# Summing the ungated attention weights of two key tiles by an accumulating DMA

## The edit

In each head group the ungated halves of tiles 3 and 4, and of tiles 9 and 10, are added by a DMA that GpSimd issues just before it gates the second of them: the buffer of the first tile gets the sum. The gated halves of these four tiles are applied alone (256 columns), and after the second tile the summed half is applied once (256 columns), with the second tile's stationary. Only the row that comes from the column of ones is read of the ungated half, so any tile's stationary will do. The ring buffers are laid out as [2, heads, queries] in place of [heads, 2 x queries], so that the half that is added is one contiguous run of 4 KB in each partition. ScalarE waits for one tile more before it overwrites the buffer of a first tile. The rest of the diff makes the table of DVE's tiles more general and changes nothing in what runs.

```diff
--- before.py
+++ after.py
@@ -349,6 +349,7 @@
 
     DVE_TILES = ((2, 5), (8, 11))
     SHOW = (1, 7)
+    FIRSTS = (3, 9)
 
     NEXT = {0: (0,), 1: (1, 2), 2: (3,), 3: (4,), 4: (5, 6), 5: (7,)}
     AFTER = {6: (0,), 7: (1,), 8: (2,), 9: (3,), 10: (4, 5), 11: (6,), 12: (7,)}
@@ -409,7 +410,9 @@
     SCALE = DH ** -0.5
     VW = H * (DH + 1) + 24
     SLOTS = G * KT
-    MINE = C.DVE_TILES[0] + C.DVE_TILES[1]
+    MINE = sum(C.DVE_TILES, ())
+    FIRSTS = C.FIRSTS
+    SHOWS = len(C.SHOW)
     N_DVE, N_POOL = len(MINE), KT - len(MINE)
     QUARTER, KHALF = PK // 4, PK // 2
 
@@ -449,7 +452,7 @@
         x1_nat = s.sb("x1_nat", [P, QT, D])
         x1_T = s.sb("x1_T", [P, SQ])
         q_f = x1_T
-        weights = [s.sb(f"weights{r}", [P, HG, 2 * SQ]) for r in range(RING)]
+        weights = [s.sb(f"weights{r}", [P, 2, HG, SQ]) for r in range(RING)]
         top4 = s.sb("top4", [P, HG * QT, 4])
         top = s.sb("top", [P, HG * QT])
         top_part = [s.sb(f"top_part{n}", [HG * QT, P], BF16) for n in range(3)]
@@ -493,6 +496,7 @@
         exp_ready = s.sem("exp_ready")
         gate_shown = s.sem("gate_shown")
         gated_dve, gated_pool = s.sem("gated_dve"), s.sem("gated_pool")
+        summed = [s.sem(f"summed{k}") for k in range(len(FIRSTS))]
         applied = s.sem("applied")
         o_copied = s.sem("o_copied")
         inv_made = s.sem("inv_made")
@@ -757,6 +761,17 @@
                 pool.wait_ge(k_cut, b * 2 + (half + 1))
                 pool.tensor_tensor(k_part[2][:, keys], k_f[:, keys], k_part[1][:, keys], ALU.subtract).then_inc(k_split, 1)
 
+            def add_sums(b, g, t, u):
+
+                n = b * SLOTS + (g * KT + t)
+                pool.wait_ge(exp_ready, n * 2 + 6)
+                if t in MINE:
+                    pool.wait_ge(gated_dve, by_dve(b, g, t))
+                else:
+                    pool.wait_ge(gated_pool, by_pool(b, g, t))
+                pool.dma_start(ring(u, g, t)[:, 1, :, :], ring(u, g, t + 1)[:, 1, :, :], accum_op=ALU.add)\
+                    .then_inc(summed[FIRSTS.index(t)], 16)
+
             def add_bo(b):
                 pool.wait_ge(x1_loaded, b * 16 + 16)
                 pool.tensor_tensor(x1_nat[:, :, :], x1_nat[:, :, :], bo_sb[:, :].unsqueeze(1).to_broadcast([P, QT, D]), ALU.add)\
@@ -775,9 +790,13 @@
                 number = front_number[b]
                 for g, t, n in walk(b):
                     if t not in MINE:
+                        if t - 2 in FIRSTS and t - 1 in MINE:
+                            add_sums(b, g, t - 2, u)
                         pool.wait_ge(exp_ready, n * 2 + 4)
                         w = ring(u, g, t)
-                        pool.tensor_tensor(w[:, :, 0:SQ], w[:, :, SQ:],
+                        if t - 1 in FIRSTS:
+                            add_sums(b, g, t - 1, u)
+                        pool.tensor_tensor(w[:, 0, :, :], w[:, 1, :, :],
                                            gate_T[:, t, :].unsqueeze(1).to_broadcast([P, HG, SQ]), ALU.mult)\
                             .then_inc(gated_pool, 1)
                     if (g, t) == (3, 0):
@@ -881,8 +900,11 @@
             def show_gate(b, g, pair):
 
                 act.wait_ge(gated_dve, by_dve(b, g, C.DVE_TILES[pair][0] - 1))
-                lo, hi = C.DVE_TILES[pair]
-                act.activation(ps_g[:, :, :], gate_T[:, lo:hi + 1:hi - lo, :], ACT.Copy).then_inc(gate_shown, 1)
+                lo, hi = C.DVE_TILES[pair][0], C.DVE_TILES[pair][-1]
+                if lo == hi:
+                    act.activation(ps_g[:, 0, :], gate_T[:, lo, :], ACT.Copy).then_inc(gate_shown, 1)
+                else:
+                    act.activation(ps_g[:, :, :], gate_T[:, lo:hi + 1:hi - lo, :], ACT.Copy).then_inc(gate_shown, 1)
 
             def prologue():
                 act.sem_inc(exp_ready, 2)
@@ -911,10 +933,11 @@
                         earlier = side_number[b - 1]["sum2"] if g == 0 else side.get(f"sum{(g - 2) % G}")
                         copy_sums(n - 1, earlier)
                     w = ring(u, g, t)
-                    act.wait_ge(applied, n + 1)
+                    held = n >= RING and (n - RING) % KT in FIRSTS
+                    act.wait_ge(applied, n + (2 if held else 1))
                     for e in range(2):
                         act.wait_ge(s_ready, n * 2 + (e + 1))
-                        act.activation(w[:, 2 * e:2 * e + 2, SQ:], ps_s[e][:, :].rearrange("p (h q) -> p h q", h=2),
+                        act.activation(w[:, 1, 2 * e:2 * e + 2, :], ps_s[e][:, :].rearrange("p (h q) -> p h q", h=2),
                                        ACT.Exp).then_inc(exp_ready, 1)
                     if t in C.SHOW:
                         if g == 0:
@@ -1101,10 +1124,11 @@
                             residual(J, b - 1)
                     if t - 1 in MINE:
                         dve.wait_ge(exp_ready, n * 2 + 2)
-                        dve.wait_ge(gate_shown, (b * G + g) * 2 + (t > C.SHOW[1]) + 1)
+                        shown = next(k for k, tiles in enumerate(C.DVE_TILES) if t - 1 in tiles)
+                        dve.wait_ge(gate_shown, (b * G + g) * SHOWS + shown + 1)
                         w = ring(u, g, t - 1)
-                        dve.tensor_tensor(w[:, :, 0:SQ], w[:, :, SQ:],
-                                          ps_g[:, MINE.index(t - 1) % 2, :].unsqueeze(1).to_broadcast([P, HG, SQ]), ALU.mult)\
+                        dve.tensor_tensor(w[:, 0, :, :], w[:, 1, :, :],
+                                          ps_g[:, C.DVE_TILES[shown].index(t - 1), :].unsqueeze(1).to_broadcast([P, HG, SQ]), ALU.mult)\
                            .then_inc(gated_dve, 1)
                     for step in steps[1:]:
                         sweep(*step)
@@ -1163,11 +1187,24 @@
                     pe.wait_ge(gated_pool, by_pool(b, g, t))
                 if t == 0:
                     pe.wait_ge(o_copied, b * G + (g + 1))
+                if t - 1 in FIRSTS:
+                    pe.wait_ge(summed[FIRSTS.index(t - 1)], 16 * (b * G + g + 1))
                 for j in range(HG):
                     h = HG * g + j
                     place = NP * (j % 2) + j // 2
-                    last = pe.matmul(ps_o[32 * j:32 * j + 32, :], values[u][:, t, (DH + 1) * h:(DH + 1) * h + 32],
-                                     ring(u, g, t)[:, place, :], start=(t == 0), stop=(t == KT - 1))
+                    stationary = values[u][:, t, (DH + 1) * h:(DH + 1) * h + 32]
+                    if t in FIRSTS or t - 1 in FIRSTS:
+                        last = pe.matmul(ps_o[32 * j:32 * j + 32, 0:SQ], stationary, ring(u, g, t)[:, 0, place, :],
+                                         start=(t == 0), stop=(t == KT - 1))
+                    else:
+                        last = pe.matmul(ps_o[32 * j:32 * j + 32, :], stationary, ring(u, g, t)[:, :, place, :],
+                                         start=(t == 0), stop=(t == KT - 1))
+                if t - 1 in FIRSTS:
+                    for j in range(HG):
+                        h = HG * g + j
+                        place = NP * (j % 2) + j // 2
+                        last = pe.matmul(ps_o[32 * j:32 * j + 32, SQ:], values[u][:, t, (DH + 1) * h:(DH + 1) * h + 32],
+                                         ring(u, g, t - 1)[:, 1, place, :], start=False, stop=(t == KT - 1))
                 last.then_inc(applied, 1)
 
             def job(J, name, b, u, c=None):
```

## The computation

```python
logits = einsum('bhqd,bhkd->bhqk', q, k) / sqrt(dh) + (1 - mask) * -1e9
attn = softmax(logits, axis=-1)            # normalized over all keys, ungated
attn = attn * group_prob[:, None, :, :]    # then gated, by query and key
out = einsum('bhqk,bhkd->bhqd', attn, v)
```

## Baseline

| | before |
|---|---|
| time, median of 3 (lowest to highest) | 2224.04 us (2214.43 to 2225.07) |
| the profiled execution: time, span | 2217.75 us, 2216.2 us |
| TensorE busy | 2012.0 us (91%) |
| DVE busy | 1728.3 us (78%) |
| GpSimd busy | 1515.6 us (68%) |
| ScalarE busy | 1399.2 us (63%) |
| granted clock of TensorE, mean | 0.959 |

### Profiler output for the unedited kernel

The page is one execution under the profiler, slowest core; times in us unless marked ns, Lnnn a source line. Parts: engine busy times, 40 slices in busy tenths (PEclk is TensorE's granted clock), DMA queues, the critical chain, the costliest instruction groups (busy, mean ns, idle before and its releaser), DMA issues. The chain is left out here.

```text
span 2216.2 us, 44218 instructions
## 1 busy us (share of the span) xinstructions
PE 2012.0 (91%) x15930; PEld 791.8 (36%) x15930; DVE 1728.3 (78%) x3045; ACT 1399.2 (63%) x2578; POOL 1515.6 (68%) x724
## 2 busy tenths in 40 slices
PE   7569999999999999999999999999999999599998
PEld 4332332323233333323232333232333232167776
DVE  6536878787878787978787878787878888288886
ACT  3123777777677777676767676767676766444443
POOL 0213989898889797979798988888888889500000
PEclk8656999999999999999999999999999999899999
DMA  1222323232323232323232323232323220200000
GB/s 56 78 68 73 86 62 88 73 77 71 80 70 81 67 82 66 82 67 80 68 80 68 80 70 77 70 80 70 81 82 70 76 56 7 58 15 10 19 9 10
DMA packets 108656, 142.05 MB, mean 64 GB/s; under 512 B 19064, under 2 KB 84906, under 8 KB 108458
## 3 DMA queue, kind: packets, MB, share of 16 engines
q1 hardware_dynamic: 84020, 76.01, 14.4%
q10 hardware_dynamic: 23158, 59.19, 9.0%
q0 software_dynamic: 1280, 4.20, 0.5%
HBM read 76.75 MB, written 6.29 MB: 37 GB/s over the span
## 5 line engine op out<-in xcount | busy, mean ns | idle before, releaser
L780 POOL TENSOR_TENSOR x_weights<-x_weights,x_gate_T 128x1024 f32<-128x1024 f32 x576 | 1350.9, 2371 | 301.6 <-ACT x_weights L917 301.0
L967 DVE TENSOR_REDUCE x_top<-x_ps_r 128x2 f32<-128x800 f32 (+1 forms) x1024 | 994.7, 988 | 318.1 <-PE x_ps_r L1136 308.0
L917 ACT ACTIVATE x_weights<-x_ps_s 128x512 f32<-128x512 f32 x1664 | 903.7, 596 | 429.9 <-PE x_ps_s L1152 421.0
L1169 PE MATMUL x_ps_o<-x_weights,x_values 128*32 128x512 f32 x6656 | 887.0, 605 | 22.1 <-ACT x_o_sb L875 21.8
L1136 PE MATMUL x_ps_r<-x_k_aug,x_q_aug 57*128 57x400 bf16 (+1 forms) x2048 | 362.8, 339 | 4.8 <-DMA x_k_aug<-x_row_bf 3.4
L1152 PE MATMUL x_ps_s<-x_q_aug,x_k_aug 60*128 60x256 bf16 x3328 | 326.0, 274 | 23.9 <-ACT x_weights L917 10.1
L1106 DVE TENSOR_TENSOR x_weights<-x_weights,x_ps_g 128x1024 f32<-128x1024 f32 x256 | 309.8, 1210 | 16.6 <-ACT x_weights L917 16.6
L1152 PEld LDWEIGHTS x_ps_s<-x_q_aug,x_k_aug 60*128 60x128 bf16 x3328 | 110.4, 95 | 592.7 <-ACT x_weights L917 429.1
L1169 PEld LDWEIGHTS x_ps_o<-x_weights,x_values 128*32 128x32 f32 x6656 | 133.1, 108 | 209.8 <-issue 134.6
L1445 POOL DMA_DIRECT2D out_dram<-moe_res x8 | 6.1, 758 | 286.2 <-DVE moe_res L1666 286.2
L1136 PEld LDWEIGHTS x_ps_r<-x_k_aug,x_q_aug 57*128 57x128 bf16 x2048 | 102.4, 94 | 205.1 <-DVE x_top L967 113.0
(11 more groups left out here) (186 smaller groups left out, 1546.6 us busy)
## 6 DMA issues: line engine op xcount, KB each, us to landing
x_k_aug<-x_k_part SPq DMA_DIRECT2D x896, 52.0 KB
x_nat<-in_mask_BxSxS_ik_dram ACTq DMA_DIRECT2D x16, 1601.0 KB, 8.9
x_nat<-in_fside_BxSxS_dram ACTq DMA_DIRECT2D x16, 1601.0 KB, 9.4
x_ctx_nat<-in_ctx_dram SPq DMA_DIRECT2D x16, 768.0 KB
x_q_aug<-x_q_part SPq DMA_DIRECT2D x224, 32.0 KB
x_q_aug<-x_top_part SPq DMA_DIRECT2D x192, 2.0 KB
wav_xin<-in_x_dram SPq DMA_DIRECT2D x8, 256.0 KB, 2.9
x_dram<-wav_x POOLq DMA_DIRECT2D x8, 256.0 KB, 2.5
```

Of the source, the lines that this page charges most:

```text
L780: pool.tensor_tensor(w[:, :, 0:SQ], w[:, :, SQ:], gate_T[:, t, :].unsqueeze(1).to_broadcast([P, HG, SQ]), ALU.mult)\
L917: act.activation(w[:, 2 * e:2 * e + 2, SQ:], ps_s[e][:, :].rearrange("p (h q) -> p h q", h=2), ACT.Exp).then_inc(exp_ready, 1)
L967: dve.tensor_reduce(top4[:, :, :].rearrange("p (e i) h -> p e i h", e=2)[:, :, j * QT + qt, part], bank_pair(m)[:, :, 0:PART[part]], AX_X, ...
L1169: last = pe.matmul(ps_o[32 * j:32 * j + 32, :], values[u][:, t, (DH + 1) * h:(DH + 1) * h + 32], ring(u, g, t)[:, place, :], start=(t == 0 ...
```

## Expected

TensorE was taken to bound the kernel where the change acts. From 2224 us, less 68 for weighted sums, plus 10 for starts and weight loads and 18 for GpSimd, came 2184; the prediction was 2186 us, range 2150 to 2262.

## Measured

Run time went up by 7.1%.

The changed kernel takes 2381.18 us (median of 4, 2373.74 to 2388.97) and the kernel before 2224.56 us in the same runs: a ratio of 1.0713, 95% interval 1.066 to 1.0765, slower by 157 us. The profiled execution has a span of 2383.9 us at a mean granted clock of 0.922.

What follows compares the result with a forecast made beforehand.

Steps and rivals of the forecast that it cites:

- saving of 58 us on TensorE: Weighted sums in the cross pass: 68 us at most saved, less 10 us for starts and weight loads, leaves 58 us.
- 18 us for GpSimd: Issuing 128 accumulating transfers on GpSimd: some of its delays reach TensorE, charged as 18 us, an estimate.
- A sum has about 6.4 us, so it is mostly in time: Landing of the summed half: weights apply four slots after scores, leaving about 6.4 us against about 5 with the issue.
- up to one slot behind: GpSimd gating nine tiles of 2.37 us per head group: it lags at most one slot, 2.0 us.
- 85% busy: GpSimd over the cross pass: its load before the change, said to rise to about 92% with 99 us of issues.
- The 95%: GpSimd's load in a cross pass made shorter by the change, from 85% before it.
- The landing time: Each 512 KB accumulating transfer: 3.8 us in proportion to other transfers, about 5 us with the issue.
- All on TensorE's path: Cross pass, TensorE busy 375.6 of 400 us: the whole 58 us saved there was to shorten the kernel.
- The strongest way to the other side: Accumulation at half rate lands in 8 us or more, TensorE waits twice per head group: 2330 us worst; slower 0.27.

## Review

### Why the prediction was wrong

The prediction was 2186 us, from a saving of 58 us on TensorE less 18 us for GpSimd. The kernel takes 2381 us, 157 more than before and outside even the 2330 us that was named as the worst.

**The main cause.** One of the eight transfers of a batch element lands too late: the sum of tiles 9 and 10 in the second head group. TensorE stands for 7.6 to 8.2 us in 14 batch elements and 4.8 in one, 115 us, and what it does just after runs at the lower clock. With this one pair put back in its old form the kernel took 2260.7 us beside 2217.4 for the kernel before, so the pair makes 157 - 43 = 114 us. Two things add up there. GpSimd issues the transfer only 2.4 us before TensorE wants it, and the transfer lands after 10.1 us (medians), behind a gate load of 1601 KB that was issued 2 us earlier. The wait falls into one slot, the time of one key tile of one head group, and this slot was 8.9 us longer than before. With the load issued after the sum had landed, it was 5.1 us longer; with a GpSimd job of 2.1 us moved behind the issue as well, 1.8 us. Neither kernel came back to the time of before (2323.4 and 2316.0 us): in the first most of the excess is still in this slot, and in the second TensorE waited in a later slot for the keys, now made later (31.7 us in all).

**"A sum has about 6.4 us, so it is mostly in time" failed, and the trace of before showed it.** This step put nothing into the sum for a late transfer. Its figure supposed that GpSimd issues when the exponentials are there. It is that way in the first head group, where the second tile is applied 7.7 us after the issue. In the second one GpSimd also makes the next batch element's keys and queries. Timelines of GpSimd and of ScalarE in that group, kernel before:

```profile
893.97 2.37 POOL L780 TENSOR_TENSOR x_weights<-x_weights,x_gate_T 128x1024 f32<-128x1024 f32 x1
896.29 1.78 POOL L758 TENSOR_TENSOR x_k_part<-x_k_f,x_k_part 128x832 bf16<-128x832 f32 x1
898.02 16.33 POOL L780 TENSOR_TENSOR x_weights<-x_weights,x_gate_T 128x1024 f32<-128x1024 f32 x7
```

```profile
894.88 1.11 ACT L917 ACTIVATE x_weights<-x_ps_s 128x512 f32<-128x512 f32 x2
...
899.42 0.38 ACTq L806 DMA_DIRECT2D x_nat<-in_fside_BxSxS_dram  x1
```

Seven multiplies run without a pause from 898.02 us: GpSimd is behind. The exponentials that end at 896.0 us are tile 10's; their multiply is the second of the seven and starts about 4.4 us later. That is more than two slots of 2.0 us, where the prediction had GpSimd "up to one slot behind". The gate load stands in the same stretch, at 899.42. A mean of "85% busy" hid both. (The 95% that the prediction gives for a shorter pass is 94% by its own figures; the sum does not use it.)

**The landing time was about right where nothing large stood ahead.** About 5 us with the issue was estimated, and 5.2 us is the median of all 128. By the Trainium skill, "DMA: Bandwidth & Descriptors", Anatomy of one DMA, a GpSimd transfer takes 2.0 us and its bytes at 436 GB/s, which is an estimate of 3.2 us for 512 KB; this accumulating transfer never took less than 4.5 us, and the measurement decides. What was left out is company. Of the late sum's 5 us over the usual, 3.3 pass before its first packet moves: that packet starts 4.8 us after the issue, and 1.4 to 1.5 us after it at the other seven places (medians). In one case, from the issue to 4.65 us after it, the gate load moved 1.33 MB at 88.5% of the DMA engines' time and the sum nothing; in the next 4.2 us the sum moved all of its 0.52 MB while ScalarE's queue, with the rest of the load, and the placing of keys moved 0.50 MB. The same page (Queues, rings and completion order) says that each DMA engine goes round the queues that have work, a packet at a time. The second stretch agrees with that, with three queues moving data; the first does not show it. With the gate load issued after the sum, the first packet came after 1.7 us. Why the sum stands behind a load that is already under way stays open.

**"All on TensorE's path" failed.** The prediction read 375.6 busy of 400 us as a bound. The saving on TensorE itself was forecast well: with the transfers and their wait taken out, and TensorE's new matmuls kept (its denominators lack the second tile of each pair), the weighted sums took 54.6 us less, where 68 - 10 = 58 had been predicted. (A set of eight half-width matmuls takes 0.64 us alone where half of 1.07 is 0.53, and the two sets of a pair's second tile take 1.07 us together, so each pair saves 0.43 us.) But that kernel took 2204.8 us beside 2221.3, a gain of 16.5 us. The rest lay in slots that are closed by the round of scores, two exponentials and scores again, which lasts 1.62 us whatever TensorE does beside it.

**The strongest way to the other side** was named with up to 2330 us, by a late transfer twice per head group. A late transfer it was, but in one pair of eight, and for 8 us. That it was not late by a rate halved everywhere, as this way supposed, the median of 5.2 us shows. Its own figures do not quite fit: a landing of 8 us is 1.6 us over the 6.4, not 1.3, and half of the 166 us would make 2249, not 2260.

**Whether GpSimd's 18 us were right stays open, though what they rested on was low.** An issue takes 0.87 us where 0.77 was taken from a smaller store, 111.9 us in all, and GpSimd stands idle for another 82.6 us before the issues, 0.57 us before most of them. With the one late pair in its old form, though, TensorE waited only 1.1 us in all for GpSimd's multiplies; it waited 16.7 us for late sums and 19.2 us for the small transfers of the maxima. The other seven transfers cost about 43 + 16.5 = 60 us in time, of which these two kinds of wait are 36. What part GpSimd's own time makes was not separated.

**The clock.** Windows in the changed kernel, five of 2 us around the end of one wait, and the whole slot after the wait in a later batch element (busy us of PE, PEld, DVE, ACT and POOL, then the granted clock, the DMA share and GB/s):

```profile
852.00:854.00 2.00, 0.00 (x0) 0.00 (x0) 0.00 (x0) 0.00 (x0) 2.00 (x2) 0.67 1.05 237
854.00:856.00 2.00, 0.00 (x0) 0.00 (x0) 0.00 (x0) 0.00 (x0) 2.00 (x2) 0.50 0.81 206
856.00:858.00 2.00, 1.30 (x16) 0.67 (x16) 0.00 (x0) 0.00 (x0) 0.77 (x1) 0.50 0.55 127
858.00:860.00 2.00, 1.75 (x16) 0.44 (x8) 0.86 (x1) 0.40 (x1) 0.00 (x0) 0.62 0.51 104
860.00:862.00 2.00, 1.72 (x16) 0.50 (x16) 1.03 (x2) 0.98 (x4) 0.00 (x0) 1.00 0.06 13
...
1212.69:1216.30 3.61, 3.16 (x17) 0.65 (x15) 1.44 (x2) 1.45 (x3) 0.00 (x0) 0.50 0.02 4
```

TensorE had been idle since 848.9 us; the clock falls to 0.50, its 1.2 GHz level, and is back at 1.00 in the fifth row. The half-width sets after the wait take 1.08 us in place of 0.64. The Trainium skill ("TensorE: Matmul & The Clock Gate", What's actually happening) calls the throttled state the default, which activity releases; the rows agree. How long it stays low differs. In the case of the first five rows the next slot already runs at 1.00, and so it does in two others of 14 batch elements (0.98 in one); there it is 0.4 us shorter than before. In the other 11 it runs at 0.50, as in the last row, and is 0.8 us longer. So the low clock costs 1.2 us in this slot where it lasts. The slot behind it, which starts at the low clock in these 11, is 1.0 us longer in them and as before in the three. The slower sets ahead of these slots come on top.

### What to carry to other kernels

When a new transfer goes into a pipeline, look for the worst slot and not for the mean: where does the issuing engine run behind, and which large load of another engine is on the DMA engines just then? The timeline of the kernel before shows both. Before a saving on a busy engine is counted, time one round of the loop that closes a slot; where a slot lasts as long as that round, the saving is lost (here 38 of 55 us). And a load or a job that is moved away from one transfer meets the next one, so count what waits for it at its new place.

### What the runs showed of the hardware that was not expected

A transfer that is issued behind a large load of another queue may not move at all at first. The sum issued 2 us after the 1601 KB load started its first packet after 4.8 us in the median; with no such load ahead, the same kind of transfer started after 1.4 to 1.5 us.

An instruction's recorded length can grow without its taking more time. GpSimd's multiply of 128x1024 is recorded with 2.35 to 2.40 us everywhere in the kernel before, and of the changed kernel without transfers. With the transfers the record is 2.50 to 2.69 us at most positions, and the mean of the group grows from 2371 to 2566 ns. But five multiplies in a row of the changed kernel take

```profile
1997.92 11.90 POOL L799 TENSOR_TENSOR x_weights<-x_weights,x_gate_T 128x1024 f32<-128x1024 f32 x5
```

11.90 us. The first starts 0.27 us before the issue ahead of it ends, so that leaves 2.33 us each, the same as the 16.33 us for seven in the kernel before. From the end of one multiply to the end of the next it is 2.31 us with transfers and 2.32 without. The records overlap more; the work is not slower. GpSimd's busy time as a whole says so too: it grew by 110.6 us (1515.6 to 1626.2), and the issues alone are 111.9.

A matmul set of half the columns is not half as long: 0.64 us for 256 columns against 1.07 for 512, if it stands alone. Two of them in a row overlap and take 1.07 us together, so their recorded times can't be added.
